# A state product moved to another PSUM quarter, a new order of work, and a turned operand in an index inversion

## The diff under test

The product of state and queries goes to the quarter of bank 7 two chunks further on, and alternates with the other state product. What reads bank 7 swaps the halves of the partitions back. All pieces of work of the attention get new numbers, and they are sorted over the whole stage, not step by step. In `invert` the operand that the matmuls stream has its 160 columns adjacent; ScalarE writes both of its halves in that order.

```diff
-def weave(*streams):
+def weave(streams):
-    live = [[next(s), k, s] for k, s in enumerate(streams)]
+    live = [[start + next(s), k, start, s] for k, (start, s) in enumerate(streams)]
...
-            first[0] = due
+            first[0] = first[2] + due
...
# invert
+        at_hi = [sb(f"at_hi{u}", [P, G, 2 * COLS], BF16) for u in range(2)]
...
                 need(v, placed, first + n - 1)
+                need(v, at_ready, first + n - 1)
...
-                v.tensor_tensor(at_hi[u][:, 0:COLS, :], is_hi[u][:, :, :], over(tile_1[:, t0:t0 + G], COLS), ALU.mult).then_inc(hot_ready, 1)
+                v.tensor_tensor(hi_tile[u][:, :, :], is_hi[u][:, :, :], over(tile_1[:, t0:t0 + G], COLS), ALU.mult).then_inc(hot_ready, 1)
...
-                nc.scalar.activation(at_hi[n % 2][:, COLS:, :], is_hi[n % 2][:, :, :], ACT.Copy, scale=c("place_1")).then_inc(at_ready, 1)
+                turned = lambda x: x[n % 2][:, :, :].rearrange("p c g -> p g c")
+                nc.scalar.activation(at_hi[n % 2][:, :, COLS:], turned(is_hi), ACT.Copy, scale=c("place_1"))
+                nc.scalar.wait_ge(hot_ready, 2 * (first + n) + 2)
+                nc.scalar.activation(at_hi[n % 2][:, :, 0:COLS], turned(hi_tile), ACT.Copy).then_inc(at_ready, 1)
...
-                    m = nc.tensor.matmul(self.bank[:, 5, 0:2 * COLS], is_lo[u][:, :, g], at_hi[u][:, :, g], start=n == g == 0, stop=n == STEPS - 1 and g == G - 1)
+                    m = nc.tensor.matmul(self.bank[:, 5, 0:2 * COLS], is_lo[u][:, :, g], at_hi[u][:, g, :], start=n == g == 0, stop=n == STEPS - 1 and g == G - 1)
...
# attention
+            across = lambda ch: part((ch + NC // 2) % NC)
+            halves = [(slice(P // 2 * i, P // 2 * (i + 1)), slice(P // 2 * (1 - i), P // 2 * (2 - i))) for i in range(2)]
...
# TensorE, back1
                     for ch in range(NC):
-                        yield (8, 13, 17, 21)[ch]
+                        yield (-4122, 1798, 2194, 2479)[ch]
...
-                        for k in range(2):
-                            m = pe_.matmul(bank[part(ch), 5, k * P:(k + 1) * P], WT[:, k, part(ch)], S[b][:, k, :], start=False, stop=True, skip_group_check=True)
-                        m.then_inc(WS_mm, 1)
                         if ch == 0:
                             pe_.wait_ge(*freed[7])
                         for k in range(2):
-                            m = pe_.matmul(bank[part(ch), 7, k * P:(k + 1) * P], qgT[u][:, k, part(ch)], S[b][:, k, :], start=k == 0, stop=False, skip_group_check=True)
+                            w = pe_.matmul(bank[part(ch), 5, k * P:(k + 1) * P], WT[:, k, part(ch)], S[b][:, k, :], start=False, stop=True, skip_group_check=True)
+                            m = pe_.matmul(bank[across(ch), 7, k * P:(k + 1) * P], qgT[u][:, k, part(ch)], S[b][:, k, :], start=k == 0, stop=False, skip_group_check=True)
+                        w.then_inc(WS_mm, 1)
                         m.then_inc(qS_mm, 1)
-                        yield (11, 15, 19, 21)[ch]
+                        yield (1353, 2167, -2943, -5709)[ch]
...
-                            m = pe_.matmul(bank[part(ch), 7, hd * HD:(hd + 1) * HD], Bc[u][part(ch), hd, :], us[part(ch), hd * HD:(hd + 1) * HD], start=False, stop=True, skip_group_check=True)
+                            m = pe_.matmul(bank[across(ch), 7, hd * HD:(hd + 1) * HD], Bc[u][part(ch), hd, :], us[part(ch), hd * HD:(hd + 1) * HD], start=False, stop=True, skip_group_check=True)
...
# ScalarE and VectorE, back1
-                    sc.activation(os_[:, :], bank[:, 7, 0:D], ACT.Square).then_inc(o_square, 1)
+                    for to, frm in halves:
+                        e = sc.activation(os_[to, :], bank[frm, 7, 0:D], ACT.Square)
+                    e.then_inc(o_square, 1)
...
-                    v.tensor_tensor(o3, bank[:, 7, 0:D].rearrange("p (h k) -> p h k", k=HD), over_hd(ro[:, :]), ALU.mult).then_inc(o_used, 1)
+                    for to, frm in halves:
+                        x = v.tensor_tensor(o3[to], bank[frm, 7, 0:D].rearrange("p (h k) -> p h k", k=HD), over_hd(ro[:, :])[to], ALU.mult)
+                    x.then_inc(o_used, 1)
...
             def order(stages):
+                streams = []
                 for s in range(-13, TILES + 2):
+                    start = s * 3000
...
-                    streams = [stages[name](n) for name, n in now if name in stages]
+                    streams += [(start, stages[name](n)) for name, n in now if name in stages]
...
-                    weave(*streams)
+                weave(streams)
```

More of the change, by code:

```diff
@@ L79, in done @@
         self.engine.wait_ge(self.sem, self.count)
-def weave(*streams):
-    live = [[next(s), k, s] for k, s in enumerate(streams)]
+def weave(streams):
+    live = [[start + next(s), k, start, s] for k, (start, s) in enumerate(streams)]
     while live:
         first = min(live, key=lambda t: t[:2])
-        due = next(first[2], None)
+        due = next(first[3], None)
         if due is None:
@@ L464, in invert @@
         wide = sb("wide", [P, P, G], BF16)
-        is_lo, is_hi, at_hi = ([sb(f"{n}{u}", [P, w, G], BF16) for u in range(2)] for n, w in (("is_lo", P), ("is_hi", COLS), ("at_hi", 2 * COLS)))
+        is_lo, is_hi, hi_tile = ([sb(f"{n}{u}", [P, w, G], BF16) for u in range(2)] for n, w in (("is_lo", P), ("is_hi", COLS), ("hi_tile", COLS)))
+        at_hi = [sb(f"at_hi{u}", [P, G, 2 * COLS], BF16) for u in range(2)]
         found, none = sb("found", [P, COLS]), sb("none", [P, COLS])
@@ L810, in head @@
                     r = nrm[n % XRING]
-                    yield 4
+                    yield 1529
                     g_.wait_ge(stats, n + 1)
@@ L821, in front @@
                     b, q, u = n % B, n // B % 2, n % RING
-                    yield 1
+                    yield 16
                     g_.wait_ge(g_ready, n // B + 1)
@@ L826, in front @@
                     g_.tensor_copy(gx[:, :, :], over_hd(g4[q][:, b, :])).then_inc(spread, 1)
-                    yield 3
+                    yield 137
                     g_.wait_ge(rq_sum, n + 1)
                     self.rsqrt(rq[:, :], rq[:, :], 1.0, 4e-6).then_inc(rq_ready, 1)
-                    yield 5
+                    yield 2517
                     g_.wait_ge(dc_ready, n + 1)
@@ L834, in front @@
                                      c("causal").rearrange("p (m i) -> p m i", m=2).unsqueeze(1).to_broadcast([P, H, 2, HD]), ALU.mult).then_inc(dm_ready, 1)
-                    yield 5
+                    yield -2596
                     g_.wait_ge(qkn_ready, n + 1)
@@ L839, in front @@
                     g_.tensor_tensor(kc[u][:, :, :], kq[:, 2, :, :], over_hd(gamma[u][:, H:2 * H]), ALU.mult).then_inc(kvg_ready, 1)
-                    yield 5
+                    yield 2710
                     g_.wait_ge(silu, 2 * (n + 1))
@@ L843, in front @@
                     g_.tensor_tensor(vb[u][:, :, :], vg[:, 0:H, :], over_hd(half4[q][:, b, :]), ALU.mult).then_inc(kvg_ready, 1)
-                    yield 5
+                    yield -1819
                     need(g_, og_ready, n - RING + 1)
@@ L848, in back1 @@
                 def back1(n):
-                    yield 6
+                    yield 2164
                     g_.wait_ge(ro_sum, n + 1)
@@ L853, in back2 @@
                 def back2(n):
-                    yield 2
+                    yield 126
                     g_.wait_ge(square_b, n + 1)
@@ L858, in route @@
                 def route(n):
-                    yield 0
+                    yield -60
                     g_.wait_ge(stats_r, n + 1)
@@ L876, in head @@
                 def head(n):
-                    yield 23
+                    yield 2510
                     pe_.wait_ge(h_ready, n + 1)
                     turned(h, 4, h_turned, hT_ready, n + 1)
-                    yield 26
+                    yield 2934
                     pe_.wait_ge(hT_ready, n + 1)
@@ L890, in front @@
                     for i, (w, no, signal) in enumerate(((self.w_qk, 3, qk_mm), (self.w_vg, 2, vg_mm))):
-                        yield (0, 2)[i]
+                        yield (-258, 371)[i]
                         pe_.wait_ge(hT_ready, n + 1)
@@ L897, in front @@
                         freed[no] = (silu, 2 * n + i + 1)
-                    yield 7
+                    yield 1194
                     sums = bank[:, 0, 16:16 + 3 * H]
@@ L908, in front @@
                     freed[0] = (dc_ready, n + 1)
-                    yield 18
+                    yield 2273
                     pe_.wait_ge(qg_ready, n + 1)
                     turned(flat(qg), 3, qg_turned, qgT_ready, n + 1)
-                    yield 20
+                    yield -362
                     pe_.wait_ge(tq_ready, n + 1)
@@ L923, in back1 @@
                     b, q, u = n % B, n % 2, n % RING
-                    yield 4
+                    yield 526
                     pe_.wait_ge(nw_ready, n + 1)
@@ L932, in back1 @@
                     freed[4] = (W_ready, n + 1)
```

(112 more changed lines are left out.)

6 lines of the change are left out of this document (3 added, 3 removed).

## The program it belongs to

```python
x = x + 0.5 * ffn(layernorm(x))      # 8 experts, top 2, capacity 1280 per expert
x = x + attn(layernorm(x))
x = x + 0.5 * ffn(layernorm(x))
...
# in attn, per batch and head, state S of 32 x 32:
def step(S, inp):
    q_t, k_t, v_t, b_t, g_t = inp
    Sg = jnp.exp(g_t)[..., None, None] * S
    kS = jnp.einsum('bhk,bhkv->bhv', k_t, Sg)
    S = Sg + jnp.einsum('bhk,bhv->bhkv', b_t[..., None] * k_t, v_t - kS)
    o_t = jnp.einsum('bhk,bhkv->bhv', q_t, S)
    return (S, o_t)
...
# in ffn: which token sits in which slot of which expert
disp = jnp.zeros((E, capacity + 1, D), x.dtype).at[se, pos].set(xf[st])
```

## Where the time went without the edit

| what | number |
|---|---|
| median of the runs | 3527.11 us |
| profiled execution | 3530.84 us |
| its span | 3529.0 us |
| TensorE matmul busy | 3225.2 us (91%) |
| TensorE weight load busy | 2804.0 us (79%) |
| VectorE busy | 2408.0 us (68%) |
| ScalarE busy | 1322.5 us (37%) |
| GpSimd busy | 1651.1 us (47%) |

### Its profile

One profiled execution on the slowest core, in us unless ns is written; L12 is line 12 of the kernel. 1 busy time (PEld: TensorE's weight loads), 2 busy tenths in 40 slices (PEclk: granted clock), 3 DMA queues, 4 the chain that ended last, 5 costly groups with the idle time before them and its releaser, 6 DMA issues. The chain is left out here.

```text
span 3529.0 us, 93217 instructions
## 1 busy us (share of the span) xinstructions
PE 3225.2 (91%) x38300; PEld 2804.0 (79%) x38300; DVE 2408.0 (68%) x5201; ACT 1322.5 (37%) x2912; POOL 1651.1 (47%) x1800
## 2 busy tenths in 40 slices
PE   8479999999757999999999999999995699999998
PEld 8349999999734777777777777777774399999998
DVE  6756666665338777788788887787756566666664
ACT  2023333333222545445454454444440133333333
POOL 2215555554256555555555555554212055555552
PEclk9999999999867999999999999999996599999999
DMA  6612333332100000000000000000001023332321
GB/s 204 174 36 56 67 67 70 71 70 46 28 11 9 17 16 20 16 20 20 16 20 16 20 20 16 19 13 13 14 17 45 22 64 67 67 67 67 67 55 25
DMA packets 122629, 154.41 MB, mean 44 GB/s; under 512 B 27872, under 2 KB 108384, under 8 KB 122080
## 3 DMA queue, kind: packets, MB, share of 16 engines
q1 hardware_dynamic: 82608, 97.03, 8.9%
q0 software_dynamic: 30720, 42.62, 7.6%
q10 hardware_dynamic: 8880, 8.79, 0.7%
HBM read 101.34 MB, written 55.45 MB: 44 GB/s over the span
## 5 line engine op out<-in xcount | busy, mean ns | idle before, releaser
L678 DVE TENSOR_TENSOR act_low<-th,act 128x512 fp32r<-128x512 f32 x320 | 392.7, 1227 | 223.6 <-ACT act L655 223.6
L655 ACT ACTIVATE act<-th 128x512 fp32r<-128x512 f32 x320 | 202.4, 632 | 631.8 <-DVE th L675 631.8
L578 PE MATMUL bank<-dT,wg 128*128 128x256 f32 x1280 | 368.7, 288 | 3.0 <-DVE dT_low L662 3.0
L578 PE MATMUL bank<-wd,act 128*128 128x256 f32 x1280 | 360.6, 282 | 2.0 <-DVE act_low L678 1.8
L578 PE MATMUL bank<-dT,wu_low 128*128 128x256 f32 x1280 | 361.5, 282 | 0.0
L578 PE MATMUL bank<-dT_low,wg 128*128 128x256 f32 x1280 | 361.2, 282 | 0.0
L578 PE MATMUL bank<-dT_low,wu 128*128 128x256 f32 x1280 | 361.1, 282 | 0.0
L578 PE MATMUL bank<-dT,wg_low 128*128 128x256 f32 x1280 | 360.7, 282 | 0.0
L578 PE MATMUL bank<-dT,wu 128*128 128x256 f32 x1280 | 360.7, 282 | 0.0
L578 PE MATMUL bank<-wd_low,act 128*128 128x256 f32 x1280 | 360.4, 282 | 0.0
L578 PE MATMUL bank<-wd,act_low 128*128 128x256 f32 x1280 | 359.5, 281 | 0.0
(11 more groups left out here) (269 smaller groups left out, 8546.4 us busy)
## 6 DMA issues: line engine op xcount, KB each, us to landing
stage<-in_wg SPq DMA_DIRECT2D x16, 1024.0 KB, 5.0
stage<-in_wu SPq DMA_DIRECT2D x16, 1024.0 KB, 5.0
stage<-in_wd SPq DMA_DIRECT2D x16, 1024.0 KB, 5.5
x<-in_x SPq DMA_DIRECT2D x16, 512.0 KB, 5.5
tmp_xn<-xn ACTq DMA_DIRECT2D x16, 512.0 KB, 6.0
x<-tmp_x SPq DMA_DIRECT2D x64, 128.0 KB, 2.1
out<-x SPq DMA_DIRECT2D x64, 128.0 KB, 2.1
tmp_xn<-xn SPq DMA_DIRECT2D x64, 128.0 KB, 2.3
```

What stands on the lines that cost most here:

```text
L578: m = nc.tensor.matmul(out, left[x].bitcast(F32R), right[y].bitcast(F32R), start=first and n == 0, stop=last and n == 2)
L655: nc.scalar.activation(act_[par][0][:, 2 * r:2 * r + 2, :].rearrange("p f w -> p (f w)").bitcast(F32R), th[q][:, :], ACT.Copy).then_inc(ac ...
L678: v.tensor_tensor(rest.bitcast(F32R), th[q][:, :], lead, ALU.subtract).then_inc(act_ready, 1)
```

## Timing with the edit

The edit saved 1.4% of the run time.

The kernel after takes 3477.29 us, median of four runs (3475.53 to 3481.25), against 3526.5 us for the kernel before beside it: 0.9861 of the time, 95% interval 0.9847 to 0.9875. That is 49 us less. The forecast of 131 us less was right in sign and 2.7 times too large.

What follows compares the result with a forecast made beforehand. The prediction took TensorE to bound the attention's steady stretch. Net 109 us from the state products and 22 us from the two inversions made 131 us less: likeliest 3396 us, range 3315 to 3485 us.

Steps and rivals of the forecast that it cites:

- 109 us from the state products: Attention: overlapping the two state products, less new waiting, saves net 1.7 us per tile over 64 tiles, 109 us.
- 22 us from the inversions: Inversion: faster matmuls leave ScalarE's two copies as limit, about 3.2 us per step against 4.8; 11 us less each.
- The steady stretch: TensorE as the limit: Attention's steady stretch: TensorE sets the pace, busy 668.25 of 680 us, VectorE 545.72, ScalarE 329.89.
- The overlap of products in different quarters: Attention: products writing different PSUM quarters run side by side, 40 ns each instead of about 153 ns in one quarter.
- The size of the overlap's gain: Attention: alternating quarters halves the two state products' 137.1 us, 69 us less over 28 tiles, 2.4 us per tile.
- What is paid back: Attention: the update product, directly behind both state products for the last two chunks, adds 0.7 us waiting per tile.
- The halved square and gate operations: Attention: these add under 0.5 us per tile to ScalarE and to VectorE, which have slack.
- The rival by which the new order would cost more waiting than the overlap returns: Attention: new places make TensorE wait over 2.4 us per tile, about 3590 us; slower by over 0.2% given 0.09.

## Afterwards

### Why the prediction was right in sign and wrong in size

**The main cause of the measured 49 us.** The largest net gain is the shorter ramp of the attention, the stretch from its first w_ba product to its first state product. The new order alone, without the moved product, took it from 174.5 to 136.5 us, 38 us less. The second gain is the overlap of the state products: with the product moved alone, in the old order, the stretch from the first to the last state product became 41 us shorter. Of that the new order took back 14 us, since alone it made that stretch 13.9 us longer. The two inversions, 3 us longer each, and some 3 us at the end of the attention, whose cause was not looked for, took back another 9 us. These parts are read from single profiled executions, whose spans lie 55 us apart.

**How much of the forecast came true.** Its two terms, 109 us from the state products and 22 us from the inversions, became 26 us and minus 6 us. The larger part of what was gained came from the ramp, which the forecast didn't look at. That the measured 3477.29 us lies inside the range of 3315 to 3485 us is therefore luck: with a ramp as long as before the kernel would be outside it.

**The steady stretch: TensorE as the limit.** Right. The forecast started from TensorE busy for 668 of 680 us and from VectorE at 546 us. When TensorE's waiting in the changed kernel was filled with other products, the time fell by another 39 us to 3437.95 us, with TensorE busy for 674 of 680 us and VectorE for 576 us. So it is TensorE's own work that sets the step there.

**The overlap of products in different quarters.** Right in kind: in the trace after, the products of a pair start within 10 ns. The Trainium skill, in "TensorE: Matmul & The Clock Gate", Part 3 on packing small matmuls, says that products whose outputs lie in distinct groups of 32 partitions run concurrently; the trace agrees, with the third chunk's eight instructions ending after 0.63 us instead of 1.06.

**The size of the overlap's gain.** Here lies the largest error in the steady stretch. The forecast halved the busy times of the two state products' lines, 137.1 us in 28 tiles, 4.9 us per tile, and so took 2.4 us. But the end of each product overlaps the start of what follows, and the busy time of a line counts it in full. From start to next start a chunk's two products cost 0.99 us (1902.98 to 1903.97), 3.96 us per tile. After the change they cost 0.56 us where work follows directly (1916.61 to 1917.17), 2.24 us per tile: 1.7 us saved, not 2.4. Counted in the same way over the 40 tiles in the middle, the two products cost 4.04 us per tile before and 2.39 us after.

**What is paid back.** The forecast put 0.7 us per tile of new waiting against the gain, and that was about right. Over the same 40 tiles TensorE idles 0.38 us per tile before and 1.15 us after. The update product alone, which needs the copy `us` of its chunk, waits 0.92 us, 0.46 us in each of two chunks (25.7 us in 680). What was put at nothing is a second part: the new order makes TensorE's other pieces longer, by 0.31 us per tile after the change. With the new order alone the stretch took 13.9 us more than before, though TensorE idled less (busy for 672.7 of 680 us, before 668.3). For one, from start to next start the router's four instructions take 0.61 instead of 0.44 us, and the four of w_vg 1.88 instead of 1.76 us. Why they do was not tried. From the first product of `vb` and `TT` of one tile to that of the next, the step was 24.49 us before and 23.92 us after. That is 0.57 us less, 1.65 saved less 0.77 of idle time less 0.31, where 1.7 us were forecast. What the wait for the copy costs is shown, not only argued: with the transposition of qg and four products of w_p put into the two gaps, the idle time fell to 0.21 us, the step to 23.13 us and the kernel to 3437.95 us.

The halved square and gate operations add about 0.4 us per tile to ScalarE and to VectorE (from 10.7 to 21.2 us and from 11.5 to 23.6 us in 680), as forecast. The rival by which the new order would cost more waiting than the overlap returns did not come about: the idle time grew by 0.77 us, not by over 2.4.

**The inversion.** Wrong in sign. The forecast took ScalarE's two copies at what it called their least, the 1363 ns of the old copy, 3.2 us per step with handovers, and so 11 us less for each inversion. Each took 3 us more. The turned copies took 2724 and 2509 ns, and a step 5.07 us (from one is_hi at 198.33 us to the next at 203.40), against 4.74 us before (197.54 to 202.28). The matmuls did become faster, as expected: 338 ns each instead of 478, 18.6 instead of 38.1 us in all. They now wait for ScalarE. The step that failed is to price an instruction in a new layout by its old layout: the turned copy reads elements that lie 32 bytes apart, as the old matmul did. The Trainium skill, in "Advanced Engine Details and Errata", section on SBUF cachelines, says that accesses that go to a new 16-byte line each time are slowed; the trace agrees on both engines, 1363 against 2724 ns for ScalarE and 478 against 338 ns for the matmul. That the distance of the elements is what slows the copy was not tried by itself.

**The ramp.** Left out of the forecast, which put it at nothing without a reason, and the largest net gain. The ramp is bound by chains from engine to engine: before the change TensorE is busy for 109 of its 174.5 us, after it for 89 of 136.5 us. Two swaps account for it. TensorE's old order put a tile's w_ba product, which needs the copy of its turned input, before the w_qk product of an older tile, which was ready. With that order put back in the ramp alone, the ramp became 22.6 us longer. VectorE's old order copied the w_ba product of a tile before it took the statistics of the next. With that put back alone, the ramp became 14.1 us longer. Together they are 36.7 of the 38.0 us, if they add up, which was not tried.

### What to carry to other kernels

When two products are made to overlap, look at what the second one used to cover: here a copy between two dependent products, and filling the two gaps with ready work gave back 39 us. Size an overlap from start to next start on the timeline, not from the busy times of lines, and price a copy in a turned layout by an instruction in that layout. A fixed order of issue is also the order of the ramp: there a ready piece behind one that waits costs time in every step, and in this kernel less by the wait than by products that then took longer at a lower granted clock (18.2 of 22.6 us).

### What the runs showed of the hardware that was not expected

The order of two pieces also changed the clock that TensorE was granted. Take one step of the ramp. After the change, with w_qk directly behind the transposition, TensorE ran from 1009.1 to 1011.7 us at a mean granted clock of 0.74, and at 1.00, which is 2.4 GHz, right after; the four instructions of w_qk took 2.54 us. With w_ba put back in between, TensorE was busy for only 0.69 of the 1.4 us ahead of w_ba, the granted clock was 0.50 (1.2 GHz) from 1013.0 to 1019.0 us, and the same four took 3.76 us. The windows views, after and with w_ba first (stretch, its length, busy time of PE, PEld, DVE, ACT and POOL with instructions, granted clock, DMA share, GB/s):

```profile
1009.10:1011.70 2.60, 2.60 (x9) 1.28 (x7) 0.00 (x0) 0.62 (x2) 2.60 (x6) 0.74 0.16 50
1011.70:1015.60 3.90, 3.70 (x17) 2.02 (x16) 2.82 (x6) 1.82 (x3) 1.19 (x3) 1.00 0.00 0
```

```profile
1013.00:1014.40 1.40, 0.69 (x2) 0.29 (x2) 0.06 (x1) 0.63 (x2) 1.40 (x3) 0.50 0.16 51
1014.40:1015.30 0.90, 0.89 (x5) 0.90 (x5) 0.00 (x0) 0.00 (x0) 0.90 (x2) 0.50 0.19 66
1015.30:1019.00 3.70, 3.70 (x6) 1.63 (x7) 0.00 (x0) 0.00 (x0) 0.98 (x3) 0.50 0.00 0
```

So w_qk, measured from the start of h's transposition, starts 1.8 us later (2.28 instead of 0.48 us) and, at the lower clock, lasts 1.2 us longer.

The same holds over the whole ramp. With w_ba first, the wait for the copy hT grew from 2.9 to 9.3 us, 6.4 us of the 22.6. The same 838 matmuls kept TensorE busy for 107.2 us instead of 89.0, at a mean granted clock of 0.66 instead of 0.72. The w_qk products' line in the ramp, after and with w_ba first (number, busy us, mean ns of one, idle before):

```profile
L902 PE MATMUL bank<-w_qk,hT 128*128 128x512 f32 x36 | 23.9, 800 | 0.0
L902 PE MATMUL bank<-w_qk,hT 128*128 128x512 f32 x36 | 33.6, 1089 | 0.0
```

In the steady stretch of the kernel before, at a granted clock of 1.00, one of them took 613 ns. Of the 22.6 us that this swap cost in the ramp, 18.2 are thus longer busy time of TensorE, and only 4.4 are longer idle time. That the clock alone makes the products longer was not tried apart from the order.
